# Graph attention with residual norm: the loads of the turned weights go by target rows, not by source rows

## The diff under test

The 1 MB that a phase loads to `e_t` is the same, in four transfers of 256 KB, each made of runs of 2 KB. Before, transfer `a` takes the 32 source rows of block `a`, a closed piece of DRAM, and writes 2 KB to each of 128 partitions; its dimensions are 4 blocks, 32 rows, 512 elements. After it, transfer `b` takes block `b` of all 128 source rows, 2 KB in every 8 KB, and writes 8 KB to each of 32 partitions; its dimensions are 32 rows, 4 source blocks, 512 elements. The four are issued in the order 0, 2, 1, 3. Each still adds 16 to `moved`.

```diff
-                width = GG * TH * NODES // BLOCKS
-                for a in range(BLOCKS):
-                    rows = slice(BLOCK * a, BLOCK * (a + 1))
-                    sp.dma_start(e_t[:, width * a:width * (a + 1)], blocks_d[f % 2, rows].rearrange("j b m c -> b j (m c)")
+                for b in (0, 2, 1, 3):
+                    rows = slice(BLOCK * b, BLOCK * (b + 1))
+                    sp.dma_start(e_t[rows, :].rearrange("p (a c) -> p a c", a=BLOCKS),
+                                 blocks_d[f % 2, :, b].rearrange("(a j) m c -> j a (m c)", a=BLOCKS)
                                  ).then_inc(moved, 16)
```

## The computation

```python
q, k, v = (split_heads(x @ W.T) for W in (Wq, Wk, Wv))
a = einsum('bhnd,bhmd->bhnm', q, k) * D ** -0.5 + 2 * adj[:, None]
a = where(any(a != 0, axis=-1, keepdims=True), a, -inf)
p = softmax(a); p = where(isnan(p), 0, p)
o = einsum('bhnm,bhmd->bhnd', p, v)
out = layernorm(x + merge_heads(o) @ Wo.T)
```

## Where the time went without the edit

| | before |
|---|---|
| measured time, median of 3 | 2162.87 us |
| profiled execution, its own time | 2158.4 us |
| span of the profile | 2156.6 us |
| busy: TensorE, VectorE, ScalarE, GpSimd | 1841.4, 1596.7, 1398.7, 905.7 us |
| mean granted clock of TensorE | 0.924 |
| traffic by DMA | 382.52 MB, mean 177 GB/s |
| loads of `e_t` | 508 of 256 KB |
| saves to `blocks` | 254 of 512 KB |

### Its profile

The page is one execution under the profiler, slowest core; times in us unless marked ns, Lnnn a source line. Parts: engine busy times, 40 slices in busy tenths (PEclk is TensorE's granted clock), DMA queues, the critical chain, the costliest instruction groups (busy, mean ns, idle before and its releaser), DMA issues. The chain is left out here.

```text
span 2156.6 us, 45319 instructions
## 1 busy us (share of the span) xinstructions
PE 1841.4 (85%) x14370; PEld 1479.6 (69%) x14370; DVE 1596.7 (74%) x5815; ACT 1398.7 (65%) x5134; POOL 905.7 (42%) x1516
## 2 busy tenths in 40 slices
PE   8888898889888888888888888898888988988885
PEld 6676676767676766766776766676666766766664
DVE  7777777777777777777777777777777777776774
ACT  6666666666666666666666666666666766666663
POOL 2244444444444444444444344444444444444432
PEclk9899999999999999999999999999998999999997
DMA  5455555555555555555555555545555555555443
GB/s 195 150 172 187 177 181 189 176 176 176 189 180 175 190 174 176 181 194 179 173 184 186 175 180 183 184 171 182 184 181 172 178 187 178 172 183 178 169 157 121
DMA packets 263183, 382.52 MB, mean 177 GB/s; under 512 B 12960, under 2 KB 143008, under 8 KB 262816
## 3 DMA queue, kind: packets, MB, share of 16 engines
q1 hardware_dynamic: 262368, 378.59, 51.6%
q10 hardware_dynamic: 576, 1.05, 0.1%
HBM read 212.86 MB, written 166.72 MB: 176 GB/s over the span
## 5 line engine op out<-in xcount | busy, mean ns | idle before, releaser
L700 ACT ACTIVATE e_sb<-neg_a,neg_max 128x128 f32<-128x128 f32 x2048 | 792.8, 391 | 157.5 <-DVE neg_max L852 157.5
L852 DVE CUSTOM_DVE_ANT_0 neg_a<-ps_s,adj_sb 128x128 f32<-128x128 f32 x2048 | 442.4, 286 | 237.7 <-PE ps_s L537 237.7
L470 PE MATMUL ps_w<-xt_hi,w_lo 128*128 128x512 f32 x1020 | 465.7, 457 | 0.0
L471 PE MATMUL ps_w<-xt_lo,w_hi 128*128 128x512 f32 x1020 | 443.2, 434 | 0.0
L557 PE MATMUL ps_o<-e_t,v_sb 128*32 128x128 f32 x4080 | 178.7, 329 | 299.2 <-DMA e_t<-blocks 299.2
L700 ACT ACTIVATION_READ_ACCUMULATOR e_sb<-neg_a,neg_max 128x1 f32 x2048 | 389.2, 190 | 0.0
L350 POOL TENSOR_TENSOR o_lo<-o_sb,o_hi 128x512 fp32r<-128x512 f32 x126 | 162.7, 1291 | 472.5 <-ACT o_sb L637 472.5
L557 PEld LDWEIGHTS ps_o<-e_t,v_sb 128*32 128x32 f32 x4080 | 137.5, 130 | 319.7 <-issue 318.1
L908 DVE STREAM_TRANSPOSE e_b<-e_sb 128x1024 f32<-128x1024 f32 x254 | 316.4, 1246 | 27.3 <-DVE e_sb L898 0.9
L366 POOL TENSOR_TENSOR x_sb<-y_sb,x_sb 128x512 f32<-128x512 f32 x122 | 155.0, 1270 | 415.9 <-ACT y_sb L637 415.9
L898 DVE SCALAR_TENSOR_TENSOR e_sb<-e_sb,r_inv 128x1024 f32<-128x1024 f32 x256 | 315.9, 1234 | 8.0 <-DVE r_inv L892 0.5
(11 more groups left out here) (104 smaller groups left out, 2861.6 us busy)
## 6 DMA issues: line engine op xcount, KB each, us to landing
blocks<-e_b SPq DMA_DIRECT2D x254, 512.0 KB, 7.9
e_t<-blocks SPq DMA_DIRECT2D x508, 256.0 KB
x_sb<-x SPq DMA_DIRECT2D x124, 256.0 KB, 6.6
out<-x_sb SPq DMA_DIRECT2D x124, 256.0 KB, 6.7
xt_raw<-xt SPq DMA_DIRECT2D x120, 256.0 KB, 6.4
adj_sb<-adj SPq DMA_DIRECT2D x32, 256.0 KB, 6.4
v_sb<-wk ACTq DMA_DIRECT2D x4, 256.0 KB, 6.3
neg_a<-xt SPq DMA_DIRECT2D x4, 256.0 KB, 5.9
```

The costliest lines, as they stand in the source:

```text
L470: pe.matmul(out, lhs_lo(c), rhs_hi(c), start=(c == 0), stop=False)
L471: pe.matmul(out, lhs_hi(c), rhs_lo(c), start=False, stop=False)
L700: last = act.activation(e_sb[:, i, h, :], neg_a[:, i, h, :], ACT.Exp, scale=-1.0, bias=neg_max[:, i, h:h + 1], accum_out=sums[:, i, h:h + 1])
L852: last = dve.tensor_tensor_reduce(out=neg_a[:, i, h, :], in0=ps_s[h][:, i * NODES:(i + 1) * NODES], in1=adj_sb[:, g % PAIR, i, :], scale=- ...
```

## Timing with the edit

Change in run time: -19.6%.

The changed kernel takes 1739.34 us (median; 1738.08 to 1740.5) against 2163.3 us for the kernel before on the same chip: ratio 0.8038, 95% interval 0.8024 to 0.8052.

The account below looks back on a forecast made before the run. It took TensorE, with its wait for the load, to bound the kernel: 2163 us less 299 for the wait and 70 for the clock, plus 55 of new waits, gives 1850 us, range 1785 to 1945.

Parts of the forecast that it names:

- the few engines: In the load to `e_t`: four blocks outermost were read as one DMA engine each, so 4 of 16 work.
- the wait in front of the products: TensorE's idle time before products with the turned weights, ended by their load: 299.2 us, 2.67 us in phases that wait.
- the wait would go nearly whole: At TensorE's products: the faster load frees 6 us a phase, more than the 2.67 us of waiting.
- saves queued behind the load: On the load's engines: 1 MB takes about 10 us and also holds the saves behind it.
- The clock: On TensorE: 0.79 around the wait against 1.00 elsewhere; recovering part of the busy time was estimated to give 70 us.
- 55 us of new waits: On TensorE: with no slack left for banks and scores, 55 us of new waiting were set against the gain.
- the forecast's 299: The sum's term for TensorE's wait for the load: 299 us taken off 2163 us.
- 3.5 us for 1 MB at 303 GB/s: In the load: with 32 rows outermost all engines share it, so 1 MB takes 3.5 us at 303 GB/s.
- The rival of the forecast: In the load: 32-partition writes stay at 100 GB/s, hold 16 engines, saves lose about 2 us a phase: 2415 us; slower: 0.04.

## Review

### Why the change made the kernel faster, and by more than forecast

**The main cause.** A load whose outermost count was 4 ran on 4 of the 16 DMA engines. 1 MB went at about 100 GB/s with a DMA share of 0.26; TensorE stood 299.2 us before the products that needed it, on average 2.67 us in 112 of the 127 phases with a load, and behind many of these pauses the clock fell: in one phase the 32 products took 1.93 us after 4.20 us of idle TensorE, against 1.08 us in the changed kernel. With 32 rows outermost all 16 engines share the load, the wait is 5.3 us, and the time falls from 2163.3 to 1739.34 us, a ratio of 0.8038. The proof is the old load with the same four issues of 256 KB, the same quarters and all 128 partitions, but with its runs of 2 KB read as 128 outermost (and the exchange of the blocks left out): 1734.45 us. With 8 outermost it took 1754.74 us, although it still reads with gaps and its issues take longer than before (0.624 against 0.563 us); so neither reading in a row nor quicker issues explain the gain. The Trainium skill states this rule in "DMA: Bandwidth & Descriptors", section "Why a DMA increments its semaphore by 16 and not by 1": the slowest dimension of both access patterns sets how many engines, up to 16, a DMA uses, and each of them ends its share with one small write. The traces agree: the packets under 512 B rise by 4 for each load from 4 to 8 outermost and by 12 from 4 to 32.

**What the forecast had right.** It read the few engines from the low DMA share while the load was the main traffic, it named the wait in front of the products as the one that sets the phase, and it said that the wait would go nearly whole. It also said that saves queued behind the load were held up. They were: their median landing fell from 7.9 to 3.6 us, and SyncE's wait for them ahead of the loads from 463.5 to 117.8 us.

**What was wrong: two terms of the sum.** The span fell by 2156.6 - 1737.6 = 419.0 us. It divides, on TensorE, into the wait for the load (299.2 to 5.3, that is 293.9), busy time (1841.4 to 1710.1, that is 131.3) and all other idle time (16.0 to 22.2, that is 6.2 the other way): 293.9 + 131.3 - 6.2 = 419.0.

- *The clock was estimated at 70 us and gave 131.3.* The estimate was half of what the mean granted clock allowed: 1841.4 us at 0.924 would be 1701 at 1.00, so 140 us at most. In fact nearly all came back, with a clock of 0.995 after; 1710.1 us at 0.995 are the same 1701 us. The lost time lay where the idle time had been: the products after the wait went from a mean of 329 to 277 ns, and the two groups of weight products that start behind them from 457 to 406 and from 434 to 393 ns, 134 us together. Windows of the kernel before show the level (PEclk is the third number from the end):

```profile
1050.00:1052.00 2.00, 0.00 (x0) 0.00 (x0) 1.97 (x21) 1.14 (x6) 0.60 (x1) 1.00 1.05 340
1052.00:1054.00 2.00, 1.40 (x28) 1.43 (x32) 2.00 (x1) 0.00 (x0) 0.00 (x0) 0.59 0.80 266
1054.00:1056.00 2.00, 2.00 (x16) 1.39 (x9) 0.25 (x1) 1.25 (x3) 0.00 (x0) 0.56 0.26 97
1056.00:1058.00 2.00, 2.00 (x11) 1.62 (x10) 0.42 (x3) 1.48 (x8) 1.30 (x1) 1.00 0.21 61
```

  TensorE is idle through the first window; in the next two it works mostly at the lower of its two levels (1.2 instead of 2.4 GHz; granted 0.59 and 0.56), and only then at the full one. The wait's price was the idle time and this tail.

- *55 us of new waits were set against the gain, and 6.2 came.* The fear was that TensorE without slack would stand before banks and scores. ScalarE and VectorE had been late mostly because of the same load: ScalarE's 186.7 us of waiting for the products to copy and VectorE's 234.5 us of waiting for the exponentials behind those copies both go (the first falls to 5.9 us, the second is no longer among the waits of the changed kernel), and VectorE's wait for scores falls from 237.7 to 68.0 us. In one phase before, ScalarE's copy and then VectorE come late:

```profile
1054.65 0.60 ACT L637 ACTIVATE o_hi<-ps_o 128x512 fp32r<-128x512 f32 x1 [3.51 <-PE ps_o L557]
...
1057.58 0.20 DVE L883 RECIPROCAL recip<-sums 128x8 f32<-128x8 f32 x1 [3.33 <-ACT e_sb L700]
```

  VectorE's two waits before, and what is left of its wait for scores and of ScalarE's for the products after:

```profile
DVE neg_a L852 <- PE ps_s L537: 237.7, 121, 2.7
DVE recip L883 <- ACT e_sb L700: 234.5, 137, 4.9
...
DVE neg_a L852 <- PE ps_s L537: 68.0, 119, 2.7
...
ACT o_hi L637 <- PE ps_o L557: 5.9, 2, 3.2
```

  VectorE is then busy for 91% of the span, and TensorE for 98%.

So the gain from the clock was put 61 us too low and the new waits 49 us too high: 110 of the 111 us between the forecast of 1850 us and the result. (The wait gave 5 us less than the forecast's 299, and the profiled execution before the change was 5 us faster than the median; these two cancel.)

**A size that was off without cost.** The load was put at 3.5 us for 1 MB at 303 GB/s. It is slower: the four loads land in 5.7 us each in the median, and three windows while one runs show 217, 128 and 265 GB/s. It still lands ahead of the products, which in one phase come 10.4 us after the first issue.

**The rival of the forecast** was that writes to 32 partitions at a time would be no faster and hold all engines, with 2415 us. (It counted 126 phases with a load; 508 loads, four to a phase, make 127, which adds 2 us.) It did not happen. Some price may be there, and it is small: the loads land in 5.7 us against 4.3 us when each goes to all 128 partitions, and the queue's packets take 78.3% of the engines' time against 68.9%, while the two times, 1739.34 and 1734.45 us, have ratios whose intervals overlap (0.8024 to 0.8052 and 0.8012 to 0.8036). The Trainium skill, in "SBUF — State Buffer", section "Door 1: The DMA port swizzle", has 32 partitions reach 8 of 16 ports. The longer landing agrees with it; that the ports are the reason was not tried by itself, and the two kernels also read their runs in another order.

**The order 0, 2, 1, 3** has no part in it: with 0, 1, 2, 3 the kernel takes 1739.07 us, and the loads land in 5.9 us.

### What to carry to other kernels

Look at the DMA share while one transfer is the main traffic, and at the outermost count of its dimensions. Here a share of about a quarter went with a count of 4 and a half with 8, and a count of 32 or 128 brought all 16 engines in without moving more data. When a wait of TensorE goes, count the clock behind the wait too: the mean granted clock gives a bound, here 140 us, and 131 us of it came back. Before you set new waits against a gain, see which of the other engines' waits were only echoes of the one that goes.

### What had not been expected of the hardware

- An issue cost the queue's sequencer more when its load used fewer than 16 engines. With four issues a phase the median of one was 0.563 us with 4 outermost, 0.624 us with 8 and 0.426 us with 32 or 128. With 16 issues a phase this made SyncE the limit: 11.2 us of issuing with 8 outermost and 2193.13 us, against 8 us and 1792.6 us with 32. Why it costs more was not tried.
- With all 16 engines in use the load's middle still ran slowly: 128 GB/s at a share of 0.66 in one window of 2 us of the changed kernel, where the kernel before reached 303 GB/s at a share of 0.93 with other transfers. The cause stays open; TensorE waits only 5.3 us in all for these loads.
